# Local attention as 64 queries by 128 keys on two row tiles, softmax handed on for eight heads at once, norms in bursts of four

## The chip, the core and the metric

One Trainium2 chip (trn2), one of its cores. The metric is the time of one launch on the device in microseconds (us); lower is better. The engines of a core run their own instruction streams side by side and meet only at semaphores: PE (TensorE, matrix products), DVE (VectorE), ACT (ScalarE), POOL (GpSimd) and SP (SyncE, which issues the DMAs here). On one engine instructions start in the order in which they are written, so an instruction that waits holds back everything behind it.

## What is computed

A decoder layer on 16 sequences of 256 tokens, 128 features: three residual steps, each on a normalised input. The first two (a masked linear attention and a cross-attention over 1601 context tokens) are not touched except in their norms. The third is a block of depth 2 of local attention and a gated unit:

```python
def _layer(x, wqkv, qs, ksc, wo, lg, lb, w1, b1, w2, b2):
    h = shift_token(x)
    q, k, v = split(h @ wqkv)                 # 8 heads of 64
    q = l2norm(q) * qs; k = l2norm(k) * ksc
    q, k = rotary_xpos(q, k)
    o = local_attention(q, k, v)              # WINDOW = 64
    x = x + o @ wo
    h = shift_token(x)
    h = (h - mu) / jnp.sqrt(var + 1e-05) * lg + lb
    h = h @ w1 + b1
    a, g = jnp.split(h, 2, axis=-1)
    return x + (a * gelu(g)) @ w2 + b2
# local_attention: block w of 64 queries sees the keys of blocks w - 1 and w
mask = (i < j) | (i > j + WINDOW) | (j == -1)
attn = softmax(where(mask, -max, 8 * q @ k.T)); out = attn @ v
```

So each query has at most 65 keys, and each block of 64 queries needs 128 keys.

## The kernel before

Activations stay in SBUF transposed (128 features by 4096 tokens: `xT`, `zT`, `hs`), all in fp32. The program is a row of blocks with a barrier between them: norm `n1`, `retention`, norm `n2`, `cross_attention`, norm `n3`, then for each of the two layers `local_attention` (tags `l0`, `l1`), norm (`m0`, `m1`) and `gated_unit`.

**The norm** (`layer_norm`, L59) works through eight chunks of 512 tokens. PE makes the mean by a product with a matrix of 1/128, DVE subtracts it (L204), ACT squares (L229), PE makes the variance (L113), ACT forms exp(-0.5 ln(var)) for four chunks at once (Ln at L220, Exp at L232), DVE refines it with one Newton step in three operations (L174 to L179), PE spreads it over the partitions (`widen`, L141) and DVE multiplies (L210, L212). Between the variances of the second group PE does two filler products (`keep_warm`).

**Local attention** (`local_attention`, L777) goes over the 16 sequences x. One call of `turn(n, u)` per engine handles one sequence in six units s (`UNIT`, L786): two units of four heads for queries 0 to 127 (keys 0 to 127) and four units of two heads for queries 128 to 255 (keys 64 to 255, so 192 keys a head). A unit runs: `score` on PE (L955), `mask` on DVE (L1077, adds the window and takes the row maximum; `neg_top`, L1083, scales it), `exps` on ACT (L1183, one instruction per head with the row sum), `invert` and `norm` on DVE (L1090, L1096), `turn_over` on PE (L964, transposes), `copy` on ACT (L1191), `value` on PE (L978). The units are staggered by `ahead`: in one slot PE scores unit s+3, DVE masks unit s+2, ACT does the exponentials of unit s+1, DVE normalises unit s, PE transposes unit s-1 and multiplies unit s-2 by the values. `sim`, `probT`, `top` and `pss` exist twice, `prob` once per unit. Between the units every engine has work for the next sequences: q and k of x+2 (`project_qk` L921, `copy_qk` L1147, `squares` L1153, `straight_part` L1040, `sums` L1034, and on POOL `turn_halves` L876, `join` L884, `scale_keys` L892), the inverse norms of q and k by an integer start and three Newton steps on DVE (L1054 to L1065), the transposes `flip` (L941) and copies `place` (L1169) and `place_keys` (L1027) of x+1, its values (`project_v` L931, `copy_v` L1158 on ACT), and the output of x-1 (`copy_out` L1175, `project_out` L989, `add` L1104). The token shift is two DVE copies (L1020, L1021). The order on each engine is that in which its `turn` is written.

## Time and profile before

| | us |
|---|---|
| median of 3 runs | 2253.29 (2249.87 to 2253.87) |
| the profiled execution | 2256.39 |
| its span, first to last instruction | 2254.6 |
| in it the body of local attention `l0`, first mask to last addition | 430 |
| in it the norm `m0` | 31 |

Over the span PE is busy for 2007.2 us (89%), ACT for 1631.0 (72%), DVE for 1304.6 (58%) and POOL for 512.4 (23%); the mean granted clock of PE is 0.921 of full speed. In a timeline row the columns are start, duration, engine, line, operation, output<-inputs with their shapes, count, and in brackets the idle time of the engine ahead of it and what ended it. A matmul in fp32 leaves two records, so that x8 is four matmuls; a transpose leaves one. `x2` behind a row is a run of two instructions. In a windows row the columns are the stretch, its length, and the busy time of PE, PE's weight loads, DVE, ACT and POOL with their counts, the granted clock of PE, the DMA share and GB/s.

### The profile page before, as it was taken

To read this page: it belongs to the slowest core of one execution; us is meant where nothing else is said; L and a number is where in the kernel's file an instruction comes from. 1 tells how busy PE (TensorE), PEld (TensorE's weight loads), DVE (VectorE), ACT (ScalarE), POOL (GpSimd) and SP (SyncE) were. 2 spreads that over 40 slices of the span, in tenths; PEclk is the share of its full clock that TensorE was granted. 3 is DMA by queue.
4 is the path that set the end of the run, shared out by engine and by line. 5 is a ranking of instruction groups with operands and counts; after the bars stand their busy time and mean duration, and the time that the engine had idled before them with its cause. 6 is when DMAs were issued, how large, how long until landed. Compare 5 with 4: busy or idle time off the path is not lost. (4 is left out here: it accounts for less than half of the span.)

```text
span 2254.6 us, 68002 instructions
## 1 busy us (share of the span) xinstructions
PE 2007.2 (89%) x27900; PEld 1250.2 (55%) x27900; DVE 1304.6 (58%) x3762; ACT 1631.0 (72%) x2732; POOL 512.4 (23%) x357
## 2 busy tenths in 40 slices
PE   8888999999999999999868888888886888888988
PEld 5764555555555555555346556666334566566633
DVE  4445333333333333330379998997537999998754
ACT  4333799999899999999547777777434777777743
POOL 1004000000000000000255555552005555555200
PEclk9997899999999999999868888889996888888999
DMA  1001111111111111110200000000000000000000
GB/s 50 3 3 55 64 57 62 52 53 60 52 52 56 58 52 63 52 37 3 85 1 1 0 0 0 0 0 1 0 0 0 1 1 0 0 0 0 0 5 33
DMA packets 32077, 57.06 MB, mean 25 GB/s; under 512 B 5328, under 2 KB 26704, under 8 KB 31824
## 3 DMA queue, kind: packets, MB, share of 16 engines
q1 hardware_dynamic: 31824, 53.34, 6.8%
q8 instruction: 201, 3.29, 0.6%
q14 instruction: 52, 0.43, 0.1%
HBM read 21.35 MB, written 2.10 MB: 10 GB/s over the span
## 5 line engine op out<-in xcount | busy, mean ns | idle before, releaser
L672 ACT ACTIVATE x_probs<-x_pss 128x1024 f32<-128x1024 f32 x832 | 806.6, 1021 | 52.5 <-PE x_pss L593 37.7
L607 PE MATMUL x_acc<-x_probs,x_v 128*32 128x256 f32 x6656 | 437.9, 381 | 0.0
L593 PE MATMUL x_pss<-x_qx,x_kx 32*128 32x256 bf16 x9984 | 350.0, 271 | 11.0 <-ACT x_probs L672 4.2
L593 PEld LDWEIGHTS x_pss<-x_qx,x_kx 32*128 32x128 bf16 x9984 | 222.3, 93 | 198.2 <-ACT x_probs L672 181.4
L1183 ACT ACTIVATE prob<-l_sim,l_neg_top,l_inv_norm 128x192 f32<-128x192 f32 (+1 forms) x512 | 259.9, 509 | 90.0 <-DVE l_neg_top L1083 88.9
L876 POOL TENSOR_TENSOR l_turned_half<-l_raw,l_tabB 128x512 f32<-128x512 f32 x128 | 223.6, 1768 | 445.5 <-ACT l_raw L1147 445.5
L955 PE MATMUL l_pss<-l_kT,qz 128*128 128x192 f32 (+1 forms) x1024 | 206.7, 339 | 114.1 <-DVE l_top L1077 114.1
L955 PEld LDWEIGHTS l_pss<-l_kT,qz 128*128 128x128 f32 x1024 | 166.3, 210 | 178.7 <-DVE l_top L1077 151.2
L607 PEld LDWEIGHTS x_acc<-x_probs,x_v 128*32 128x32 f32 x6656 | 206.5, 110 | 92.9 <-issue 8.7
L719 DVE COPY x_vnext<-x_psp 128x128 f32<-128x128 f32 (+1 forms) x199 | 59.2, 298 | 317.4 <-PE x_psp L571 312.1
L648 POOL COPY x_zq<-zT 128x256 f32 (+1 forms) x15 | 6.0, 401 | 771.0 <-PE x_psp L578 690.4
L884 POOL TENSOR_TENSOR l_direct<-l_direct,l_turned_half 128x1024 f32<-128x1024 f32 x64 | 160.0, 2500 | 5.0
L1169 ACT ACTIVATE qz<-l_psqk 64x512 f32<-64x512 f32 x128 | 75.8, 592 | 114.5 <-PE l_psqk L941 113.0
L1096 DVE TENSOR_TENSOR prob<-prob,l_inv_total 128x384 f32<-128x384 f32 (+1 forms) x192 | 155.2, 808 | 5.6
L978 PE MATMUL l_pso<-l_probT,l_vt 128*64 128x128 f32 x1536 | 140.2, 307 | 0.2
L921 PE MATMUL l_psqk<-w_wqkv,shifted 128*128 128x512 f32 x256 | 131.4, 638 | 10.0 <-DVE shifted L1021 5.1
L1077 DVE CUSTOM_DVE_ANT_0 l_sim<-l_pss,w_window 128x192 f32<-128x192 f32 (+1 forms) x512 | 139.2, 316 | 0.4
L964 PE MATMUL l_pst<-w_identity,prob 128*128 128x128 f32 x768 | 129.3, 296 | 2.6 <-ACT l_probT L1191 2.3
L941 PE MATMUL l_psqk<-w_identity,l_direct 128*128 128x128 f32 x512 | 100.8, 361 | 32.5 <-POOL l_direct L892 29.9
L1191 ACT ACTIVATE l_probT<-l_pst 128x512 f32<-128x512 f32 x192 | 112.8, 587 | 18.6 <-PE l_pst L964 17.8
L978 PEld LDWEIGHTS l_pso<-l_probT,l_vt 128*64 128x64 f32 x1536 | 89.3, 148 | 53.6 <-issue 53.0
L964 PEld LDWEIGHTS l_pst<-w_identity,prob 128*128 128x128 f32 x768 | 105.0, 155 | 9.5 <-issue 3.6
(178 smaller groups left out, 2948.5 us busy)
## 6 DMA issues: line engine op xcount, KB each, us to landing
x_kx<-x_kp SPq DMA_DIRECT2D x96, 208.0 KB, 2.3
x_cT<-in_context SPq DMA_DIRECT2D x16, 832.0 KB, 5.8
x_qx<-x_qp SPq DMA_DIRECT2D x48, 192.0 KB, 2.3
xT<-in_x SPq DMA_DIRECT2D x8, 256.0 KB, 5.1
out_x<-xT SPq DMA_DIRECT2D x8, 256.0 KB, 2.1
w_wqkv<-in_f_wqkv SPq DMA_DIRECT2D x2, 768.0 KB, 4.8
w_w<-in_f_w SPq DMA_DIRECT2D x2, 384.0 KB, 3.4
w_wo<-in_f_wo SPq DMA_DIRECT2D x2, 256.0 KB, 4.9
```

The lines of the kernel that those rows point to most:

```text
L593: ins = pe.matmul(pss[bank(k, 2 * p + r // 2)][:, r % 2, e, :], kx[par][rows, g, j * P:(j + 1) * P], qx[par][rows, g, a * S:(a + 1) * S], ...
L607: ins = pe.matmul(acc[32 * r:32 * r + 32, 0:S], v[:, j, g, r, :], probs[SLOT[p]][r // 2][:, r % 2, e, :], start=(u == 0), stop=(u == UNITS ...
L672: act.activation(probs[SLOT[p]][y][:, :, :, :], pss[bank(k, 2 * p + y)][:, :, :, :], ACT.Sigmoid, scale=HD ** -0.5).then_inc(weighed, 1)
L876: pool.tensor_tensor(heads(turned_half[t][:, :, lo:lo + FD // 2]), heads(raw[t][:, :, frm:frm + FD // 2]), table(tabB, t, lo, lo + FD // 2 ...
L884: pool.tensor_tensor(direct[u][t][:, :, :], direct[u][t][:, :, :], turned_half[t][:, :, :], ALU.add).then_inc(joined, 1)
L921: ins = pe.matmul(psqk[:, m * FH:(m + 1) * FH, :], hs[u][:, t * P:(t + 1) * P], w["wqkv"][:, m * INNER:(m + 1) * INNER], start=True, stop= ...
L955: ins = pe.matmul(scores_of(pss[s % 2], s)[:, m, :], qz[u][:, h, blk * P:(blk + 1) * P], kT[u][:, h // 2, lo:hi], start=True, stop=True)
L964: ins = pe.transpose(pst[:, m * P:(m + 1) * P], prob[s][:, m * P:(m + 1) * P], w["identity"][:, :])
L978: ins = pe.matmul(pso[64 * (h % 2):64 * (h % 2) + 64, h // 2, blk * P:(blk + 1) * P], vt[u][:, j, h * FD:(h + 1) * FD], probT[s % 2][:, at ...
L1077: ins = dve.tensor_tensor_reduce(out=scores_of(sim[r], s)[:, m, :], in0=scores_of(pss[r], s)[:, m, :], in1=w["window"][:, blk, lo:hi], sca ...
L1096: dve.tensor_tensor(probs_of(s), probs_of(s), inv_total[s % 2][:, 0:nh].unsqueeze(2).broadcast_to([P, nh, hi - lo]), ALU.mult).then_inc(no ...
L1183: ins = act.activation(probs_of(s)[:, m, :], scores_of(sim[r], s)[:, m, :], ACT.Exp, bias=neg_top[r][:, m:m + 1], scale=inv_norm[u][:, blk ...
```

## The change

Local attention has a new unit of work: a *half* b of a sequence, with all eight heads. Half 0 is queries 0 to 127 with keys 0 to 127. Half 1 is queries 128 to 255 as two blocks of 64 queries, each with its own 128 keys, so every softmax row has 128 columns. A sequence has two halves where it had six units.

- PE: scores contract over 64 rows instead of 128 with half of them zero: heads in pairs (e = 0, 1) on partitions 0 to 63 and 64 to 127, into two banks `pss[e]`. Half 0 has 8 such products, half 1 has 16 of 64 queries each. Transposes fall from 24 to 16 per sequence. `value` has 8 products of 128 columns and 16 of 64; the values of tokens 64 to 191 come from a copy `vmid`.
- SP: the token shift and `vmid` are DMAs now (four per sequence, 64 partitions each).
- DVE: `mask`, `norm` (with the reciprocal in it) and `neg_top` take eight heads at once; `copy_v` moves here from ACT; the inverse norm is a floor (`floor_of`), then three small operations on a start value from ACT.
- ACT: `roots` (Ln, Exp of 128x32), one `place_queries` per tile for two halves before. `exps` runs all eight heads of a half.
- The staggering by `ahead` is gone: every engine runs the two halves in the order written in its `turn(x)`.
- Norms: squares have eight tiles, six means before the first variances, the four variances of a group in one burst without filler, one Newton operation less (a factor -0.5 moved into `pick`), and the ACT table set with both Ln and Exp loaded once.

The diff, cut to its core (the four `turn(x)` in it are those of POOL, PE, DVE and ACT, in this order; `later(x, 2)` is the sequence two after x):

```diff
+            def variances(g):
+                pe.wait_ge(square_ready, base + 4 * g + 4)
+                for c in range(4):
+                    ins = pe.matmul(var[g][32 * c:32 * c + 32, :], ones_mean[:, 0:32], square[4 * g + c][:, :],
+                                    start=True, stop=True)
+                ins.then_inc(var_ready, 1)
...
-            for n in range(5):
+            for n in range(6):
                 mean_of(n)
-            for n in range(4):
-                variance(n)
-            for n in range(5, NCH):
+            variances(0)
+            for n in range(6, NCH):
                 mean_of(n)
-            keep_warm(WARM, wide[0])
-            for n in range(4, NCH):
-                variance(n)
-                keep_warm(2, wide[0])
-            for n in range(4):
-                widen(n)
-            keep_warm(WARM, mean[0])
-            for n in range(4, NCH):
-                widen(n)
+            variances(1)
+            keep_warm(WARM)
+            widen(0)
+            keep_warm(WARM)
+            widen(1)
...
-                done = (run * NG + g) * 3
+                done = (run * NG + g) * 2
                 dve.wait_ge(guess_ready, (run * NG + g) * 2 + 2)
                 dve.scalar_tensor_tensor(rsquare[g][:, :], var[g][:, :], eps[:, 0:1], rsquare[g][:, :],
                                          ALU.add, ALU.mult).then_inc(newton, 1)
                 dve.wait_ge(newton, done + 1)
-                dve.tensor_scalar(rsquare[g][:, :], rsquare[g][:, :], -0.5, 1.5, ALU.mult, ALU.add).then_inc(newton, 1)
-                dve.wait_ge(newton, done + 2)
-                dve.tensor_tensor(rstd[g][:, :], rsquare[g][:, :], rstd[g][:, :], ALU.mult).then_inc(newton, 1)
+                dve.scalar_tensor_tensor(rstd[g][:, :], rsquare[g][:, :], 3.0, rstd[g][:, :],
+                                         ALU.subtract, ALU.mult).then_inc(newton, 1)
...
+            def guess(g):
+                act.wait_ge(var_ready, run * NG + g + 1)
                 act.activation(rstd[g][:, :], var[g][:, :], ACT.Ln, bias=eps[:, 0:1]).then_inc(log_ready, 1)
-            act.activation(early[:, :], eps[:, :], ACT.Ln)
-            for g in range(NG):
-                for n in range(4 * g, 4 * g + 4):
-                    if n >= 4:
-                        act.wait_ge(var_ready, base + n - 3)
-                    act.wait_ge(centered, base + n + 1)
-                    act.activation(square[n % 4][:, :], dst[:, at[n]], ACT.Square).then_inc(square_ready, 1)
-                log(g)
                 act.wait_ge(log_ready, run * NG + g + 1)
                 act.activation(rstd[g][:, :], rstd[g][:, :], ACT.Exp, scale=-0.5).then_inc(guess_ready, 1)
                 act.wait_ge(guess_ready, (run * NG + g) * 2 + 1)
                 act.activation(rsquare[g][:, :], rstd[g][:, :], ACT.Square).then_inc(guess_ready, 1)
+            act.preload_act_table_set("natural_log_exp_and_others")
+            for n in range(6):
+                square_of(n)
+            guess(0)
+            for n in range(6, NCH):
+                square_of(n)
+            guess(1)
...
-    UNIT = [(0, (0, 1, 2, 3)), (0, (4, 5, 6, 7)), (1, (0, 1)), (1, (2, 3)), (1, (4, 5)), (1, (6, 7))]
-    KEYS = [(0, P), (WINDOW, S)]
-    NEWTON = 12
+def local_attention(nc, tag, zT, w, hs):
+    KEYS = [[(0, P, 0, P)], [(WINDOW, WINDOW + P, 0, WINDOW), (P, S, WINDOW, P)]]
...
+        @block.sync
+        def _(sp):
+            def shift(n):
+                if n >= 4:
+                    sp.wait_ge(v_projected, 2 * n - 6)
+                sp.dma_start(hs[n % 4][0:64, :], zT[0:64, n * S:(n + 1) * S]).then_inc(landed[n % 4], 16)
+                sp.dma_start(hs[n % 4][64:P, 1:S], zT[64:P, n * S:(n + 1) * S - 1]).then_inc(landed[n % 4], 16)
+            def middle(n):
+                sp.wait_ge(v_ready, 2 * n + 2)
+                if n >= 2:
+                    sp.wait_ge(valued, 2 * n - 2)
+                sp.dma_start(vmid[n % 2][0:64, :], vt[n % 2][64:P, 0, :]).then_inc(mid_landed[n % 2], 16)
+                sp.dma_start(vmid[n % 2][64:P, :], vt[n % 2][0:64, 1, :]).then_inc(mid_landed[n % 2], 16)
+            for n in range(4):
+                shift(n)
+            for n in range(B):
+                middle(n)
+                if n + 4 < B:
+                    shift(n + 4)
+            for u in range(2):
+                sp.wait_ge(mid_landed[u], B // 2 * 32)
...
+            def turn(x):
+                for t in range(2):
+                    turn_halves(later(x, 2), t)
+                    join(later(x, 2), t)
+                for t in range(2):
+                    scale_keys(later(x, 2), t)
...
                     if t == 0:
-                        pe.wait_ge(shifted, 2 * n + 2)
-                        at_least(pe, placed, 4 * n)
-                        at_least(pe, placed_k, 2 * n)
+                        pe.wait_ge(landed[r], 32 * (q + 1))
+                        at_least(pe, raw_ready, 2 * n)
+                        at_least(pe, placed_q, 2 * n - 2)
+                        at_least(pe, placed_k, 2 * n - 2)
...
-                    for m, h in enumerate(heads):
-                        ins = pe.matmul(scores_of(pss[s % 2], s)[:, m, :], qz[u][:, h, blk * P:(blk + 1) * P],
-                                        kT[u][:, h // 2, lo:hi], start=True, stop=True)
+                        at_least(pe, masked, 2 * n)
+                    for p in range(PH):
+                        for lo, hi, first, last in KEYS[b]:
+                            for e in range(2):
+                                rows = slice(64 * e, 64 * e + 64)
+                                ins = pe.matmul(pss[e][first:last, p, :],
+                                                qT[r % 2][rows, p, b * P + first:b * P + last],
+                                                kT[r % 2][rows, p, lo:hi], start=True, stop=True)
                     ins.then_inc(scored, 1)
...
+                    pe.wait_ge(normed, 2 * n + b + 1)
+                    at_least(pe, copied, 2 * n + b)
+                    for m in range(FH):
+                        ins = pe.transpose(pst[:, m, :], prob[b][:, m, :], w["identity"][:, :])
                     ins.then_inc(turned, 1)
...
+            def turn(x):
+                project_qk(later(x, 2), 0)
+                project_out(later(x, -1))
+                project_qk(later(x, 2), 1)
+                turn_over(x, 0)
+                score(x, 1)
+                value(x, 0)
+                flip(later(x, 1), 0)
+                project_v(later(x, 1), 0)
+                flip(later(x, 1), 1)
+                turn_over(x, 1)
+                project_v(later(x, 1), 1)
+                score(later(x, 1), 0)
+                value(x, 1)
...
+            def copy_v(x, t):
+                if exists(x):
+                    n, r, _ = x
+                    dve.wait_ge(v_projected, 2 * n + t + 1)
+                    dve.tensor_copy(vt[r % 2][:, t, :], psvy[:, :]).then_inc(v_ready, 1)
...
-                    own.step(dve.tensor_scalar(x, x, 1e-24, None, ALU.max))
-                    own.wait()
-                    own.step(dve.tensor_scalar(a.bitcast(I32), x.bitcast(I32), 1, None, ALU.logical_shift_right))
...
-                    own.step(dve.tensor_scalar(y.bitcast(I32), a.bitcast(I32), -1.0, float(0x5f3759df), ALU.mult, ALU.add))
...
+            def mask(x, b):
...
+                    c = 2 * n + b
+                    dve.wait_ge(scored, c + 1)
+                    at_least(dve, exped, c - 1)
...
+                    ins.then_inc(masked, 1)
+                    dve.wait_ge(masked, c + 1)
+                    dve.wait_ge(newton, 4 * n + 4)
+                    dve.scalar_tensor_tensor(neg_top[b][:, :], top[b][:, :], -1.0, inv_norm[r % 2][:, b, 0:FH],
+                                             ALU.mult, ALU.mult).then_inc(negated, 1)
...
+            def turn(x):
+                mask(x, 0)
+                add(later(x, -1))
+                straight_part(later(x, 2), 0)
+                norm(x, 0)
+                mask(x, 1)
+                sums(later(x, 2), 0)
+                straight_part(later(x, 2), 1)
+                copy_v(later(x, 1), 0)
+                place_keys(later(x, 1), 0)
+                sums(later(x, 2), 1)
+                norm(x, 1)
+                floor_of(later(x, 2))
+                place_keys(later(x, 1), 1)
+                copy_v(later(x, 1), 1)
+                inverse_norms(later(x, 2))
...
+            def roots(x):
+                if exists(x):
+                    n, _, _ = x
+                    act.wait_ge(newton, 4 * n + 1)
+                    act.activation(root[:, :, :], sumsq[:, :, :], ACT.Ln).then_inc(rooted, 1)
+                    act.wait_ge(rooted, 2 * n + 1)
+                    act.activation(root[:, :, :], root[:, :, :], ACT.Exp, scale=-0.5).then_inc(rooted, 1)
...
+            def exps(x, b):
+                if exists(x):
+                    n, r, _ = x
+                    c = 2 * n + b
+                    act.wait_ge(negated, c + 1)
+                    at_least(act, turned, c - 1)
+                    for head in range(FH):
+                        ins = act.activation(prob[b][:, head, :], sim[b][:, head, :], ACT.Exp,
+                                             bias=neg_top[b][:, head:head + 1], scale=inv_norm[r % 2][:, b, head:head + 1],
+                                             accum_out=total[b][:, head:head + 1])
+                    ins.then_inc(exped, 1)
...
+            def turn(x):
+                exps(x, 0)
+                copy_qk(later(x, 2), 0)
+                squares(later(x, 2), 0)
+                copy(x, 0)
+                copy_qk(later(x, 2), 1)
+                exps(x, 1)
+                copy_out(x, 0)
+                place_queries(later(x, 1), 0)
+                squares(later(x, 2), 1)
+                place_queries(later(x, 1), 1)
+                copy(x, 1)
+                roots(later(x, 2))
+                copy_out(x, 1)
+            act.preload_act_table_set("natural_log_exp_and_others")
```

On PE, inside the loop over sequences of local attention, from the transposes of one unit to the next round of the same work. Before, scores (`l_pss`) of a later unit stand ahead of each unit's transposes (`l_pst`):

```order
L941 MATMUL l_psqk<-w_identity,l_direct 128x128 x8
L955 MATMUL l_pss<-l_kT,qz 128x192 x2
L964 MATMUL l_pst<-w_identity,prob 128x128 x4
L978 MATMUL l_pso<-l_probT,l_vt 64x128 x4
L921 MATMUL l_psqk<-w_wqkv,shifted 128x512 x2
L989 MATMUL l_psvy<-l_oT,w_wo 128x256 x4
L955 MATMUL l_pss<-l_kT,qz 128x128 x4
L964 MATMUL l_pst<-w_identity,prob 128x128 x4
```

The same engine in the changed kernel, sequence 0, where no output projection comes between (the last row is half 0 of the next sequence):

```order
L915 MATMUL l_psqk<-w_wqkv,shifted 128x512 x4
L966 MATMUL l_pst<-w_identity,l_prob 128x128 x8
L955 MATMUL l_pss<-l_kT,l_qT 64x128 x16
L983 MATMUL l_pso<-l_probT,l_vt 64x128 x8
L939 MATMUL l_psqk<-w_identity,l_direct 128x128 x8
L926 MATMUL l_psvy<-w_wqkv,shifted 128x512
L939 MATMUL l_psqk<-w_identity,l_direct 128x128 x8
L966 MATMUL l_pst<-w_identity,l_prob 128x128 x8
L926 MATMUL l_psvy<-w_wqkv,shifted 128x512
L955 MATMUL l_pss<-l_kT,l_qT 128x128 x8
```

The scores of the next half (`l_pss`) stand behind the transposes of this half (`l_pst`), twice a sequence; before they were three units ahead.

On ACT in the same loop, before, from the projection copy of x+2 to the copy of its second tile: units of two heads with other work between them.

```order
L1147 ACTIVATE l_raw<-l_psqk 128x1024
L1153 ACTIVATE l_square<-l_raw 128x1024
L1183 ACTIVATE prob,l_total<-l_sim,l_neg_top,l_inv_norm 128x192 x2
L1191 ACTIVATE l_probT<-l_pst 128x512
L1183 ACTIVATE prob,l_total<-l_sim,l_neg_top,l_inv_norm 128x192 x2
L1147 ACTIVATE l_raw<-l_psqk 128x1024
```

And in the changed kernel, one whole turn:

```order
L1171 ACTIVATE l_prob,l_total<-l_sim,l_neg_top,l_inv_norm 128x128 x8
L1131 ACTIVATE l_raw<-l_psqk 128x1024
L1138 ACTIVATE l_square<-l_raw 128x1024
L1181 ACTIVATE l_probT<-l_pst 128x1024
L1131 ACTIVATE l_raw<-l_psqk 128x1024
L1171 ACTIVATE l_prob,l_total<-l_sim,l_neg_top,l_inv_norm 128x128 x8
L1162 ACTIVATE l_oT<-l_pso 128x4x128
L1154 ACTIVATE l_qT<-l_psqk 128x4x128
L1138 ACTIVATE l_square<-l_raw 128x1024
L1154 ACTIVATE l_qT<-l_psqk 128x4x128
L1181 ACTIVATE l_probT<-l_pst 128x1024
```

The copy of the projection of x+2 (`l_raw`) now follows all eight exponentials of half 0, and its second square (`l_square`) stands behind the exponentials of half 1 and two copies.

## Rows read from the trace of the kernel before

**Rows 1.** Windows: busy times in the body of local attention and in a norm.
```profile
1151.00:1581.00 430.00, 363.02 (x2202) 263.29 (x2200) 375.35 (x1209) 314.65 (x790) 215.15 (x120) 0.87 0.00 0
1581.00:1612.00 31.00, 25.44 (x96) 10.60 (x96) 20.79 (x47) 13.83 (x19) 0.00 (x0) 0.98 0.00 1
```
**Rows 2.** Timeline, DVE: the same operation in two sequences running.
```profile
1312.91 0.42 DVE L1104 TENSOR_TENSOR zT<-l_psvy,zT 128x256 f32 x1
...
1340.20 0.41 DVE L1104 TENSOR_TENSOR zT<-l_psvy,zT 128x256 f32 x1
```
**Rows 3.** Timeline, DVE: first mask and last addition of layer 0.
```profile
1151.46 0.28 DVE L1077 CUSTOM_DVE_ANT_0 l_sim<-l_pss,w_window 128x128 f32<-128x128 f32 x1
...
1580.87 0.42 DVE L1104 TENSOR_TENSOR zT<-l_psvy,zT 128x256 f32<-128x256 f32 x1 [5.96 <-PE l_psvy L989]
```
**Rows 4.** Timeline, DVE: mask of four heads, scaled maxima, q and k work.
```profile
1315.70 0.28 DVE L1077 CUSTOM_DVE_ANT_0 l_sim<-l_pss,w_window 128x128 f32<-128x128 f32 x1
...
1316.65 1.37 DVE L1083 SCALAR_TENSOR_TENSOR l_neg_top<-l_top,l_inv_norm 128x4 f32<-128x4 f32 x1
1317.94 1.21 DVE L1040 TENSOR_TENSOR l_direct<-l_raw,l_tabA 128x1024 f32<-128x1024 f32 x1
1319.08 1.21 DVE L1034 TENSOR_REDUCE l_sumsq<-l_square 128x16 f32<-128x1024 f32 x1
...
1325.36 0.16 DVE L1083 SCALAR_TENSOR_TENSOR l_neg_top<-l_top,l_inv_norm 128x4 f32<-128x4 f32 x1
```
**Rows 5.** Timeline, POOL, the same stretch.
```profile
1315.43 2.57 POOL L884 TENSOR_TENSOR l_direct<-l_direct,l_turned_half 128x1024 f32<-128x1024 f32 x1
1317.96 3.55 POOL L876 TENSOR_TENSOR l_turned_half<-l_raw,l_tabB 128x512 f32<-128x512 f32 x2
...
1327.53 2.49 POOL L892 TENSOR_TENSOR l_direct<-l_direct,l_inv_norm 128x512 f32<-128x512 f32 x2 [3.56 <-DVE l_inv_norm L1065]
```
**Rows 6.** Timeline, ACT: copy, square, the first of four exponentials, next work.
```profile
1315.40 1.02 ACT L1147 ACTIVATE l_raw<-l_psqk 128x1024 f32<-128x1024 f32 x1
1316.46 1.06 ACT L1153 ACTIVATE l_square<-l_raw 128x1024 f32<-128x1024 f32 x1
...
1318.06 0.49 ACT L1183 ACTIVATE prob<-l_sim,l_neg_top,l_inv_norm 128x128 f32<-128x128 f32 x1
...
1319.98 0.57 ACT L1158 ACTIVATE l_vt<-l_psvy 128x512 f32<-128x512 f32 x1
```
**Rows 7.** Timeline, PE, at the full clock: scores, transposes, a value projection.
```profile
1315.88 1.16 PE L955 MATMUL l_pss<-l_kT,qz 128*128 128x128 f32 x8
1316.88 0.60 PE L964 MATMUL l_pst<-w_identity,prob 128*128 128x128 f32 x4
...
1318.00 1.12 PE L931 MATMUL l_psvy<-w_wqkv,shifted 128*128 128x512 f32 x2
```
**Rows 8.** Timeline, PE, at the low clock: transposes; two 512-column products, four scores.
```profile
1326.82 1.06 PE L964 MATMUL l_pst<-w_identity,prob 128*128 128x128 f32 x4
...
1144.34 3.75 PE L921 MATMUL l_psqk<-w_wqkv,shifted 128*128 128x512 f32 x4 [1.34 <-ACT qz L1169]
1147.88 1.92 PE L955 MATMUL l_pss<-l_kT,qz 128*128 128x128 f32 x8
```
**Rows 9.** Timeline, PE, in `retention`: 16 matmuls on tiles of 32 rows.
```profile
99.58 1.12 PE L296 MATMUL r_sc<-r_qm,r_k 32*64 32x256 f32 x32
```
**Rows 10.** Windows: granted clock around PE's idle time, one turn later.
```profile
1349.00:1351.00 2.00, 0.15 (x1) 0.00 (x0) 1.97 (x2) 0.60 (x1) 2.00 (x1) 1.00 0.00 0
1351.00:1352.00 1.00, 0.00 (x0) 0.00 (x0) 1.00 (x6) 0.00 (x0) 0.25 (x1) 0.65 0.00 0
1352.66:1358.00 5.34, 5.34 (x24) 4.31 (x24) 4.92 (x16) 2.62 (x9) 2.49 (x2) 0.50 0.00 0
1358.00:1360.00 2.00, 1.51 (x11) 1.21 (x12) 1.93 (x8) 1.79 (x5) 0.00 (x0) 0.97 0.00 0
```
**Rows 11.** Timeline of the norm `m0`, ACT: a table load between Ln and Exp.
```profile
1602.56 1.28 ACT L232 ACT_TABLE_LOAD   x1
```

525 lines of the change are left out of this document (204 added, 321 removed).

## Prediction, made before the changed kernel ran

> **What bounds the kernel now.** I read the windows by stage first, then the timeline of each engine over one sequence in the middle of local attention, then the granted clock around PE's longest idle time. Nearly everything the change touches lies in the two blocks of local attention. In the body of `l0` (430 us) DVE is busy for 375 us, PE for 363, ACT for 315 and POOL for 215 [rows 1]. The same addition (L1104) comes round every 27.3 us [rows 2], and from the first mask to the end of the last addition it is 429.8 us for 16 sequences [rows 3]. `l1` looks the same. At 87% DVE is the bound, and it is a bound by amount: the six staggered units always leave it something to do. So two questions decide the change. How much work is left on each engine, and does the new order still let them work side by side?
>
> **Amount of work.** DVE loses a good deal per sequence: four of six `neg_top`, four reciprocals, six of the nine Newton operations, the two shift copies and a fifth of the softmax columns (2048 for 2560). It gains two copies of values, and 16 masks of 128 columns stay. By the durations below some 15.5 us are left of 23.4 (375 over 16): masks 3.8, `straight_part` 2.4, sums 2.4, norms 2.5, four copies of 512 columns 2.8 (an estimate), the rest 1.5. ACT loses half of the `place` work, the value copies and columns of the copies; PE loses eight transposes and columns of scores and values. By share I put neither above 18 us a sequence at the full clock, and POOL keeps its 13.4. If amount still ruled, a sequence would take some 20 us. It doesn't, by the order.
>
> **The order: one closed chain.** In the changed `turn(x)` of PE, the scores of half 1 stand behind `turn_over(x, 0)`, and the scores of half 0 of x+1 behind `turn_over(x, 1)` (L1000, L1001 and L1006 to L1008 of the changed file; the second `order` piece shows it). A transpose waits for the normalised probabilities, these for the exponentials, these for the mask of all eight heads, and the mask for the scores. So mask, exponentials, norm, transposes and scores of the next half follow one another with nothing of another half beside them, twice a sequence. The period is the sum of the chain, plus what other work stands in it. I follow it from the moment when the scores of half 0 are there (time 0).
>
> Half 0:
> - DVE is free at 0.35 (an estimate: the last of three small operations of `inverse_norms` behind `copy_v`). Mask: four heads took 0.95 us from the first start to that of `neg_top`, so eight take 1.9: 2.25 [rows 4].
> - `neg_top` took 0.16 us once and 1.37 us in the other case: it began at 1316.65 while a POOL operation ran from 1315.43 to 1318.00, and ended with it [rows 4, 5]. So it is held until POOL's current instruction ends. Here POOL does `scale_keys` then (2.49 us for two, starting when the inverse norms are ready), so it is held to 2.85 and ends at 3.0: 0.6 us of port wait.
> - Exponentials: four took 1.92 us to the start of the next work, so eight 3.85 us, with the last row sum 3.95: 6.95 [rows 6].
> - ACT's `copy_qk` of x+2 follows, 1.02 us [rows 6]: 7.95. DVE has `straight_part` of x+2 ahead of `norm(x, 0)`, and it waits for that copy. It takes 1.21 us [rows 4]: 9.15. These 2.2 us are not work of the softmax at all; they stand in the chain by the order alone.
> - Reciprocal 0.15 and norm: 1024 columns with two SBUF operands, as `straight_part`, so 1.1 us. POOL starts `turn_halves` together with `straight_part`. The pair took 3.55 us, of which 1.1 is waiting for DVE, so 1.25 us each [rows 5]. The norm is held behind the first: to 10.4, done at 11.5. Port wait 1.1.
> - Eight transposes at 0.60 us for four [rows 7]: 12.7.
> - 16 scores on tiles of 64 rows and 64 columns. The bounds are wide: four 128-column scores take 1.16 us [rows 7], so one after the other 16 take 4.2 to 4.6; in `retention` 16 matmuls of 256 columns on 32-row tiles took 1.12 us [rows 9], which only works with many at once. With half the columns but half as many tiles I take 1.05: 13.75.
>
> Half 1:
> - Mask 1.9: 15.65. POOL has done the held second `turn_halves`, `join` (to 15.15) and is in the first `turn_halves` of the second tile, to 16.4. `neg_top` ends at 16.55: 0.75 us of port wait.
> - Exponentials 3.95: 20.5. Now DVE has `sums(x+2, 1)` ahead of `norm(x, 1)`, and its square stands on ACT behind `copy_out` and `place_queries`: twice 0.57 and 1.06 [rows 6], so 22.7. Sums 1.21 [rows 4]: 23.9. Reciprocal and norm 1.25: 25.15, POOL idle by then.
> - PE has run out of work at about 17 and waits more than four us for `flip(x+1, 1)`, which needs `place_queries`. Before, the granted clock was 1.00 at the start of an idle time of 3.5 us, 0.65 in its second half, 0.50 (1.2 GHz of 2.4) for the 5.3 us of work after it and about 1 again behind these [rows 10]. So the end of this half runs at the low clock: eight transposes 2.1 us (1.06 for four), `project_v` 1.9 (half of 3.75), and the scores of x+1: eight, in pairs, like four alone, 1.92 at the low clock [rows 8]; I take 1.5, as the clock should rise within them. 30.6.
>
> So I expect **30.6 us per sequence for 27.3**. In it 2.45 us are port waits and 2.15 the low clock (0.9 + 0.8 + 0.45); without both the chain is 26.0.
>
> Two notes bear on this. Of the port waits, which the traces show on their own [rows 4, 5], the Trainium skill (GPSIMD Engine Reference, Key points) says as much: it has GpSimd sharing its SBUF interfaces with VectorE operations that have two SBUF inputs or run in a 2-port mode; it gives no length, and the rows do. Of the 1.05 us for scores, the Trainium skill (TensorEngine Tiling (Array Packing)) counts two independent tiles at 64 by 128 and four at 64 by 64. By that page 16 scores in four tiles and 8 in two are both four deep, as I took them, which speaks for the change; by the serial end of the rows the period would be some 5 us longer.
>
> **Sum over the program.** First sequences: the fill. Two tiles are projected in the same order, the inverse norm is shorter, the shift comes by DMA: 2 us less by my estimate. Last ones: turn 14 has no work of x+2 (1.02 + 1.21 + 1.1 + 1.06 + 1.21 + 0.75 = 6.4 less), and the last takes some 25 us to its addition. So the body is 14 x 30.6 + 24.2 + 25 = 477.6 against 429.8, which is +47.8, with the fill +45.8 a layer and +92 for both. One us of period is worth 30 us of time.
>
> The norms: 31 us for `m0` [rows 1]. Of four table loads three go, but only that behind the second Ln stands on the path, 1.28 us [rows 11]; the second Newton operation and the filler go; but the burst of four variances begins only when all squares are there, and stands ahead of the last two means. I take 1.6 us each, 8 for five, between 0 and 15. The DMAs of the shift are issued two sequences ahead, and `vmid` has most of a turn; both are hidden by the 30 us of a turn, and would cost about 2 us a turn if they weren't.
>
> 2256.4 + 92 - 8 = 2340 for a profiled execution; that of before lay 3 us above the median of its runs, so **2337 us**.
>
> **The rivals.**
> - *One of the two surcharges fails to come.* Without port waits (POOL's operations fall between DVE's) 30 x 2.45 less: 2263. With the full clock throughout 30 x 2.15 less: 2272. Against the first: in the traces the waits recur in the same places each turn. Against the second: rows 10.
> - *The low clock throughout.* If PE's 3 us of idle time ahead of `project_qk(x+2, 1)` (about 5 to 8) also drops the clock, transposes and scores of half 0 cost 1.8 us more: 2391; if `project_out` is then late as well, 2430. For it: PE has two idle times a turn. Against it: a clock that is low fills the first of them with work.
> - *Faster: the chain without surcharges.* 26.0 us, below the 27.3 of before; 2199. It decides at a period of 27.8: below that the kernel is faster. It needs `neg_top` and `norm` to meet POOL idle all three times and the clock to stay up over four us of idle time. If in addition I have misread the order and halves overlap, the time heads to 2100.
> - *The score tiles don't overlap*: 5 us more a turn, about 2490.
>
> **How the numbers follow.** Forecast 0.47; one surcharge missing 0.2; low clock 0.17; faster 0.12; serial tiles 0.04. The range holds 2255 to 2400: it leaves out the faster case, the serial tiles and the upper end of the low clock. Measured against the median, 0.2% is about what runs of this kernel can tell. Faster 0.14 (the faster case and a little of the second), within 0.2% 0.04, slower 0.82.
>
> **What would show it.** In the trace of the changed kernel the addition (L1097) should recur every 30 to 31 us; DVE's share of the body should fall from 87% to 50 to 60%, port waits included; its idle time should be charged to the exponentials and to the squares and `l_raw` of ACT; ACT's to `l_neg_top`; PE's to `l_prob`. `l_neg_top` (L1079) should last far over 0.16 us on average, `l_prob` (L1089) about 2 us in half 0 and 1.1 in half 1, the transposes 1.2 in half 0 and 2.1 in half 1. The forecast is wrong if DVE or PE is over 80% busy in the body, or if scores of a half start ahead of the norm of the one before.

## Result and the profile after

The changed kernel takes 2288.15 us (median of 4 runs, 2285.82 to 2290.26) against 2253.58 us for the kernel before beside it: a ratio of 1.0145, interval 1.0109 to 1.0181. It is slower by 35 us, where 84 were forecast. The profiled execution took 2287.79 us.

First the page after (busy time, share), then the windows of the body of `l0` and of the norm `n3`; they answer to [rows 1].

```profile
PE 1849.5 (81%) x28076; PEld 1108.7 (48%) x28076; DVE 1045.3 (46%) x2984; ACT 1486.5 (65%) x2521; POOL 483.7 (21%) x351
```

```profile
1123.00:1586.00 463.00, 299.37 (x2315) 200.90 (x2313) 244.60 (x827) 250.22 (x690) 196.25 (x115) 0.82 0.06 13
1070.37:1091.05 20.68, 17.09 (x80) 7.78 (x80) 13.17 (x20) 9.89 (x15) 1.24 (x4) 1.00 0.71 217
```

DVE fell from 375 to 245 us in the body, and yet the body is 33 us longer. No engine is busy for more than 65% of it (PE): the time is in the waiting. In `l1` the body is 36 us longer (466.3 for 430.0). Now DVE's timeline over one turn, for [rows 2, 4] (half 1, half 0, half 1 of the next sequence):

```profile
1333.58 0.42 DVE L1097 TENSOR_TENSOR zT<-l_psvy,zT 128x256 f32 x1 [2.58 <-PE l_psvy L993]
...
1343.46 0.77 DVE L1079 SCALAR_TENSOR_TENSOR l_neg_top<-l_top,l_inv_norm 128x8 f32<-128x8 f32 x1
...
1350.13 1.22 DVE L1034 TENSOR_REDUCE l_sumsq<-l_square 128x16 f32<-128x1024 f32 x1 [2.43 <-ACT l_square L1138]
...
1351.50 1.23 DVE L1089 TENSOR_TENSOR l_prob<-l_prob,l_inv_total 128x1024 f32<-128x1024 f32 x1
...
1360.57 0.17 DVE L1079 SCALAR_TENSOR_TENSOR l_neg_top<-l_top,l_inv_norm 128x8 f32<-128x8 f32 x1
...
1363.48 0.42 DVE L1097 TENSOR_TENSOR zT<-l_psvy,zT 128x256 f32 x1 [2.74 <-PE l_psvy L993]
...
1367.01 2.05 DVE L1089 TENSOR_TENSOR l_prob<-l_prob,l_inv_total 128x1024 f32<-128x1024 f32 x1
...
1373.13 0.76 DVE L1079 SCALAR_TENSOR_TENSOR l_neg_top<-l_top,l_inv_norm 128x8 f32<-128x8 f32 x1
```

and PE's over the same turn, for [rows 7, 8]:

```profile
1349.25 1.94 PE L939 MATMUL l_psqk<-w_identity,l_direct 128*128 128x128 f32 x8 [4.52 <-ACT l_qT L1154]
1352.78 1.97 PE L966 MATMUL l_pst<-w_identity,l_prob 128*128 128x128 f32 x8 [1.59 <-DVE l_prob L1089]
1354.54 1.91 PE L926 MATMUL l_psvy<-w_wqkv,shifted 128*128 128x512 f32 x2
1356.38 2.08 PE L955 MATMUL l_pss<-l_kT,l_qT 64*128 64x128 f32 x16
...
1365.66 3.62 PE L915 MATMUL l_psqk<-w_wqkv,shifted 128*128 128x512 f32 x4 [2.33 <-ACT l_raw L1131]
1369.12 1.09 PE L966 MATMUL l_pst<-w_identity,l_prob 128*128 128x128 f32 x8
1370.14 1.10 PE L955 MATMUL l_pss<-l_kT,l_qT 64*64 64x128 f32 x32
```

What to see: the addition is 29.90 us apart here and 29.59 on average (24 turns, 28.5 to 30.8; before it was 27.3 in every such turn). In half 1 the norm (1351.50) stands behind the sums, these wait 2.43 us for the square, and PE does its next four groups at the low clock behind 4.52 us of idle time: the granted clock is 0.50 from 1349 to 1358.5. In half 0 the norm lasts 2.05 us for 1.23, and the transposes start as it ends.

This is one of two kinds of turn. In the other (two of twelve here) `project_qk(x+2, 1)` takes 2.4 to 2.8 us, and the transposes and scores of half 0 run at the low clock behind it (granted clock 0.50 from 1219 to 1225), here PE some 140 us earlier:

```profile
1217.40 2.43 PE L915 MATMUL l_psqk<-w_wqkv,shifted 128*128 128x512 f32 x4 [2.70 <-ACT l_raw L1131]
1220.86 1.97 PE L966 MATMUL l_pst<-w_identity,l_prob 128*128 128x128 f32 x8 [1.03 <-DVE l_prob L1089]
1222.76 1.99 PE L955 MATMUL l_pss<-l_kT,l_qT 64*64 64x128 f32 x32
```

I cut the turn in two at the ends of `neg_top`: from half 0 to half 1 of the same sequence (**0 to 1**), and on to half 0 of the next (**1 to 0**). The means over twelve turns of layer 0 serve every kernel below; in layer 1 of the changed kernel they are 13.79 (four turns of 15.0) and 15.89.

| kernel | 0 to 1 | 1 to 0 | total time |
|---|---|---|---|
| predicted | 13.55 | 17.05 | 2337 |
| changed kernel | 13.49 (13.2, two of 15.0) | 16.02 | 2288 |
| DVE order | 12.18 | 13.71 | 2184 |
| GpSimd cut | 11.95 | 16.00 | 2229 |
| idle products (wide) | 13.20 | 15.88 | 2262 |
| DVE order and idle products (wide) | 11.31 | 12.54 | 2129 |
| DVE and TensorE order | 11.35 | 16.84 | 2250 |
| and ScalarE order | 11.31 | 20.52 | 2355 |

### The profile page after: what moved, and what is told of

It reads as the page before. It is cut to its first block and busy times, and to the rows that moved or that the text cites. A ratio compares the mean times of both kernels' runs of the same rounds, so it can differ in the third digit from the quotient of the medians.

```text
span 2286.0 us, 66815 instructions
## 1 busy us (share of the span) xinstructions
PE 1849.5 (81%) x28076; PEld 1108.7 (48%) x28076; DVE 1045.3 (46%) x2984; ACT 1486.5 (65%) x2521; POOL 483.7 (21%) x351
## 5 line engine op out<-in xcount | busy, mean ns | idle before, releaser
L653 ACT ACTIVATE x_probs<-x_pss 128x1024 f32<-128x1024 f32 x832 | 806.4, 1021 | 51.0 <-PE x_pss L574 34.9
L574 PE MATMUL x_pss<-x_qx,x_kx 32*128 32x256 bf16 x9984 | 348.4, 270 | 13.5 <-issue 5.7
L1171 ACT ACTIVATE l_prob<-l_sim,l_neg_top,l_inv_norm 128x128 f32<-128x128 f32 x512 | 245.3, 480 | 96.5 <-DVE l_neg_top L1079 96.5
L1181 ACT ACTIVATE l_probT<-l_pst 128x1024 f32<-128x1024 f32 x64 | 65.5, 1023 | 210.8 <-PE l_pst L966 210.8
L966 PE MATMUL l_pst<-w_identity,l_prob 128*128 128x128 f32 x512 | 105.1, 372 | 102.5 <-DVE l_prob L1089 102.5
L939 PEld LDWEIGHTS l_psqk<-w_identity,l_direct 128*128 128x128 f32 x512 | 73.1, 174 | 170.5 <-issue 139.5
L1073 DVE CUSTOM_DVE_ANT_0 l_sim<-l_pss,w_window 128x128 f32<-128x128 f32 x512 | 113.0, 286 | 91.0 <-issue 91.0
L966 PEld LDWEIGHTS l_pst<-w_identity,l_prob 128*128 128x128 f32 x512 | 83.7, 193 | 145.7 <-DVE l_prob L1089 145.7
L888 POOL TENSOR_TENSOR l_direct<-l_direct,l_inv_norm 128x512 f32<-128x512 f32 x64 | 67.2, 1070 | 247.8 <-DVE l_inv_norm L1062 247.6
L1041 DVE TENSOR_TENSOR l_direct<-l_raw,l_tabA 128x1024 f32<-128x1024 f32 x64 | 82.2, 1285 | 81.2 <-ACT l_raw L1131 81.2
L1034 DVE TENSOR_REDUCE l_sumsq<-l_square 128x16 f32<-128x1024 f32 x64 | 77.6, 1213 | 68.1 <-ACT l_square L1138 68.1
L1089 DVE TENSOR_TENSOR l_prob<-l_prob,l_inv_total 128x1024 f32<-128x1024 f32 x64 | 101.6, 1587 | 2.2
```

What stands on the lines that cost most here:

```text
L574: ins = pe.matmul(pss[bank(k, 2 * p + r // 2)][:, r % 2, e, :], kx[par][rows, g, j * P:(j + 1) * P], qx[par][rows, g, a * S:(a + 1) * S], ...
L653: act.activation(probs[SLOT[p]][y][:, :, :, :], pss[bank(k, 2 * p + y)][:, :, :, :], ACT.Sigmoid, scale=HD ** -0.5).then_inc(weighed, 1)
L939: ins = pe.transpose(psqk[:, 2 * p:2 * p + 2, :].rearrange("p h d -> p (h d)"), direct[r % 2][t][:, 2 * p:2 * p + 2, :].rearrange("p h d - ...
L966: ins = pe.transpose(pst[:, m, :], prob[b][:, m, :], w["identity"][:, :])
L1041: dve.tensor_tensor(heads(direct[r % 2][t][:, :, :]), heads(raw[t][:, :, :]), table(tabA, t, 0, FD), ALU.mult).then_inc(straight, 1)
L1073: ins = dve.tensor_tensor_reduce(out=sim[b][:, head, :], in0=pss[head % 2][:, head // 2, :], in1=w["window"][:, b, :], scale=1.0, scalar=N ...
```

## The experiments

### The norms and the attention, each alone

`n_norms` is the kernel before with the new `layer_norm` (and its `pick`); `a_oldnorms` the changed kernel with the old one.

> The kernel before with the new layer norm alone (bursts of four, two steps of refinement); the attention is untouched. From the trace of the changed kernel I read the five norms as about 28 us shorter together, most of it in the stretches in which variance products and keep-warm products no longer alternate. Theory (the norms gained that much on their own): 2253.6 - 28, so 2220 to 2232 us. Rival (my prediction's price of 1.6 us a norm was right and the rest belongs to the attention or to chance): 2242 to 2250 us.

Measured: 2225.12 us, ratio 0.9882 (0.9846 to 0.9919), 28 us less than before, as the theory had it.

> The changed kernel with the old layer norm put back; the new attention alone. Theory (two independent parts: norms -28 us, attention body +33 us and fill -4 us per layer): 2288 + 28, so 2310 to 2322 us. Rival (norms worth 8 us, attention less dear than the two bodies show): 2292 to 2300 us. If the two parts add, this kernel's distance from the changed one equals that of the kernel before with the new norm from the kernel before, to within 4 us.

Measured: 2316.88 us, ratio 1.0269 (1.0244 to 1.0294), again as the theory had it: 29 us more than the changed kernel, and 61 (by the ratio) to 64 (by the medians) more than the kernel before. The parts add: attention +61 to +64, norms -28. From the first mean to the last multiplication the five norms of the changed kernel's trace are 5.7, 7.0, 7.6, 3.3 and 5.2 us shorter (`n1`, `n2`, `n3`, `m0`, `m1`), 28.8 together. Where a norm got shorter shows best in `n3`, which gained most: 28.3 us before and 20.7 after. ACT's timeline from the table load of the first group, before, and then of the second group, after:

```profile
1096.40 1.28 ACT L232 ACT_TABLE_LOAD   x1
...
1098.89 2.17 ACT L229 ACTIVATE n_square<-zT 128x512 f32<-128x512 f32 x4
1101.08 1.28 ACT L220 ACT_TABLE_LOAD   x1
1106.08 0.69 ACT L220 ACTIVATE n_rstd<-n_var,eps 128x512 f32<-128x512 f32 x1 [3.71 <-PE n_var L113]
```

```profile
1079.36 1.13 ACT L199 ACTIVATE n_square<-zT 128x512 f32<-128x512 f32 x2
1081.68 0.69 ACT L203 ACTIVATE n_rstd<-n_var,eps 128x512 f32<-128x512 f32 x1 [1.19 <-PE n_var L92]
```

and PE's, the third and fourth of the four variances before with the filler between them, and all four after:

```profile
1103.38 1.05 PE L113 MATMUL n_var<-n_square,ones_mean 128*32 128x512 f32 x2
1104.35 0.71 PE L147 MATMUL n_wide<-ones_mean 128*128 128x128 f32 x4
1104.99 1.04 PE L113 MATMUL n_var<-n_square,ones_mean 128*32 128x512 f32 x2
```

```profile
1080.55 1.06 PE L92 MATMUL n_var<-n_square,ones_mean 128*32 128x512 f32 x8 [1.47 <-ACT n_square L199]
```

From the last square to Ln it was 5.0 us, in which PE alternated the variances with the filler `keep_warm(2)`, 1.6 us a pair. Now it is 1.2: the filler is gone, and four variances in one burst take 1.06 us, where one alone took 1.04. No run separates the two. The last square itself ends 3.2 us sooner after the norm's start (10.1 for 13.3): 1.3 of it is the table load in the first guess, 1.0 the two squares that now stand ahead of that guess. Before, this could not have helped: PE was busy with `keep_warm(8)` until 1100.14, and the first of the four squares was ready 0.6 us before that. The rest, 0.6, is the end of the norm, so what I had priced, the load behind the second Ln and the Newton step, brought no more than that in `n3`. I had taken the filler as something that fills idle time; it stood in the chain.

### Order on VectorE

```diff
                 add(later(x, -1))
-                straight_part(later(x, 2), 0)
                 norm(x, 0)
+                straight_part(later(x, 2), 0)
...
-                sums(later(x, 2), 1)
                 norm(x, 1)
+                sums(later(x, 2), 1)
```

> The changed kernel with two pairs exchanged on VectorE alone: norm of half 0 ahead of the straight part of sequence x+2, and norm of half 1 ahead of sums(x+2, 1). TensorE's order stays. Theory (the closed chain through VectorE and TensorE): in half 1 the norm starts at the exps' end instead of behind square and sums, about 2.6 us earlier, but TensorE's flip and product of v behind copy_qk then end last, so 1.0 to 2.0 us a turn is gained there; in half 0 the norm gives its 1.7 us up to project_qk(x+2, 1), which stands ahead of the transposes on TensorE and is no earlier, so nothing. 1 us of a turn is 30 us of time: 2228 to 2258 us. Rival A (the port and the amounts of work set the turn, not the order): within 6 us of 2288. Rival B (both waits of the norm are on the path alone): 3.5 to 4 us a turn, 2168 to 2183 us.

Measured: 2183.58 us, ratio to before 0.9676 (0.9651 to 0.9701); 105 us less than the changed kernel, with the same instructions. That is rival B, whose time ended at 2183: both waits of the norm were on the path. I had argued that half 0 could gain nothing, since `project_qk(x+2, 1)` at the low clock ended with the norm (1369.28 and 1369.06 above). That was one turn. In six of the first ten full turns of layer 0 of the changed kernel that product took 1.98 us, and there the norm alone ended last. With the norm early, 0 to 1 is 11.3 in the five turns of twelve with a product of 1.98 us, and 12.6 to 12.9 in those where it takes 2.4 to 3.6. In DVE's timeline the norm now starts as the exponentials end, and the straight part takes GpSimd's contention instead of it:

```profile
1291.21 0.20 DVE L1087 RECIPROCAL l_inv_total<-l_total 128x8 f32<-128x8 f32 x1 [1.55 <-ACT l_prob L1171]
1291.45 1.22 DVE L1089 TENSOR_TENSOR l_prob<-l_prob,l_inv_total 128x1024 f32<-128x1024 f32 x1
1292.59 2.29 DVE L1041 TENSOR_TENSOR l_direct<-l_raw,l_tabA 128x1024 f32<-128x1024 f32 x1
```

### GpSimd cut

GpSimd's operations in local attention keep one head of 16; the rotation of the others is left out. One of them:

```diff
-                                           heads(raw[t][:, :, frm:frm + FD // 2]),
+                                           raw[t][:, 0, frm:frm + FD // 2],
```

> The changed kernel with GpSimd's operations in the local attention cut to one head of 16 each (the rotation of the others is left out), so that GpSimd has almost no time on the port that it shares with VectorE. Theory as predicted (port waits of VectorE on the path, 2.45 us a turn): 2215 us. Theory as the changed kernel's trace reads now (neg_top held 0.6 us in half 1; the norm's 0.8 us in half 0 lie beside project_qk at the low clock, on which the transposes wait too): 0.6 us a turn, 2262 to 2275 us. Rival (the port costs nothing on the path): within 5 us of 2288.

Measured: 2229.34 us, 59 less than the changed kernel; 1.65 us a turn. Nearest is the price of the prediction (2.45 a turn), not my later reading (0.6). All of it is in 0 to 1 (13.5 to 11.95), where `neg_top` falls by 0.57 and the norm by 0.8; most of the 0.2 us that are left is in the two turns at the low clock, 12.7 and 12.8 for 15.0. DVE's norm in that stretch, then PE:

```profile
1325.50 1.25 DVE L1089 TENSOR_TENSOR l_prob<-l_prob,l_inv_total 128x1024 f32<-128x1024 f32 x1
```

```profile
1324.15 1.98 PE L915 MATMUL l_psqk<-w_wqkv,shifted 128*128 128x512 f32 x4 [2.58 <-ACT l_raw L1131]
1326.81 1.09 PE L966 MATMUL l_pst<-w_identity,l_prob 128*128 128x128 f32 x8 [0.68 <-DVE l_prob L1089]
```

### The clock

Idle products behind `project_out` and behind `project_v(x+1, 0)`: 9 and 17 of 128 columns, or 2 and 4 of 512 (`_wide`); with the DVE order 14 and 17, or 3 and 4.

```diff
                 project_out(later(x, -1))
+                fill(x, 9)
...
                 project_v(later(x, 1), 0)
+                fill(x, 17)
```

> The changed kernel with idle products (identity by identity into the transposes' bank, the sums of nothing that is read) on TensorE in its two longest gaps: 9 behind project_out, 17 behind the first product of v; every order stays. In the changed kernel's trace flip, 8 transposes, the product of v and 16 scores behind the gap in half 1 take 1.94, 1.97, 1.91 and 2.08 us at the low clock, where the same take 1.09, 1.09, 1.02 and 1.16 us at the full one. Theory (the chain waits for three of these four, and for project_qk behind the other gap: 3.62 against 1.96 us): 2.5 to 3.5 us a turn less, 30 turns: 2183 to 2213 us. Rival (these stand beside other work, the time is the order's and VectorE's): 2275 to 2292 us.

> As the changed kernel with idle products, but in 2 and 4 products of 512 columns instead of 9 and 17 of 128, so TensorE's program grows by 6 instructions a turn and not 26. In the trace with 26, TensorE stood 3.9 us before project_qk(x+2, 0) with nothing that the profile shows as a cause, in one turn of four (turns of 33 to 35 us), and the clock fell behind it; where that did not happen, turns were down to 27.2 us. Theory (the loop's jump back waits for code, the more so the longer the program; the clock itself costs 1.5 to 2.3 us a turn): 2288 - 45 to 70, so 2218 to 2243 us, and no turn above 31 us. Rival (the stall has another cause): turns of 33 us remain, 2245 to 2260 us.

> The exchanged order on VectorE (norm of each half ahead of the straight part and the sums, 2184 us) with the idle products, 14 behind project_out and 17 behind the product of v. In the trace of the exchanged order alone TensorE idles 3.1 us before project_qk(x+2, 1), which then takes 2.96 us for 1.96, and 4.2 us before the flip of half 1, behind which flip, transposes and product of v take 1.97, 1.92 and 1.82 us for about 1.1 each. Theory (both the order and the low clock are on the chain and their gains add in most part): 1.0 + 1.6 to 2.5 us a turn less, so 2080 to 2110 us. Rival (with the norm early, the copy of q and the sums end last in half 1, so the clock no longer counts): 2165 to 2185 us.

> The exchanged order on VectorE with idle products of 512 columns, 3 and 4 a turn for 14 and 17 of 128. The trace of the narrow ones has turns of 23.8 us, and two of 29.3 and 30.7 in the second layer. Theory (code after the jump): these two go, 12 us less: 2115 to 2128 us. Rival: 2130 to 2140 us with both long turns.

Measured: alone 2251.64 (narrow) and 2261.75 (wide), so 37 and 26 us less than the changed kernel where 75 to 105 and 45 to 70 were expected. On top of the DVE order 2132.65 and 2128.52, 51 and 55 less. Both expectations for the clock alone were too high, and so was the first one for both together (2080 to 2110). PE in the wide kernel shows why:

```profile
1327.60 1.09 PE L939 MATMUL l_psqk<-w_identity,l_direct 128*128 128x128 f32 x8 [1.05 <-ACT l_qT L1160]
1331.17 1.09 PE L966 MATMUL l_pst<-w_identity,l_prob 128*128 128x128 f32 x8 [2.48 <-DVE l_prob L1095]
1332.10 1.74 PE L926 MATMUL l_psvy<-w_wqkv,shifted 128*128 128x512 f32 x2
1333.77 2.06 PE L955 MATMUL l_pss<-l_kT,l_qT 64*128 64x128 f32 x16
```

The flip is fast again, but the norm behind the sums leaves PE idle for 2.48 us more, and the scores end at the low clock all the same. With the norm early that gap goes, and the granted clock is 1.00 over 200 us of the body: 26 + 105 = 131 us alone, 160 together. The order held the clock down, and kept the idle products from paying.

The narrow kernels had two long turns in one of the two layers (33.1 and 34.9 us; 29.3 and 30.7 with the DVE order), four turns apart, as long as one pass of the loop. PE in one of them:

```profile
1296.82 0.29 PE L983 MATMUL l_pso<-l_probT,l_vt 128*64 128x64 f32 x4
1301.00 2.11 PE L915 MATMUL l_psqk<-w_wqkv,shifted 128*128 128x512 f32 x3 [3.89 <-issue]
```

With 6 or 7 more instructions a turn instead of 26 or 31 no idle time of that kind is left (the longest turn is 29.8, and 25.2 with the DVE order). Transfers of the first instruction queue fall from 231 to 208. But the gain of 12 us that I expected with the DVE order came as 4, which is within the runs' scatter, and for the clock alone the wide kernel is slower, not faster (2261.75, above both ranges), though its stalls are gone: the narrow one has turns of 27.2 us that the wide one has but once. Why is open.

### The order on TensorE, and on ScalarE

On top of the DVE order:

```diff
                 project_out(later(x, -1))
-                project_qk(later(x, 2), 1)
                 turn_over(x, 0)
                 score(x, 1)
+                project_qk(later(x, 2), 1)
                 value(x, 0)
                 flip(later(x, 1), 0)
                 project_v(later(x, 1), 0)
-                flip(later(x, 1), 1)
                 turn_over(x, 1)
+                flip(later(x, 1), 1)
```

> The changed kernel with the same two pairs exchanged on VectorE, and on TensorE project_qk(x+2, 1) moved behind the scores of half 1, and flip(x+1, 1) behind the transposes of half 1. Theory (the closed chain): both waits of the norm now leave the path: 1.7 us in half 0 and 2.6 us in half 1, so a period of about 25.3 us for 29.5, and 2150 to 2175 us. Rival A (amounts of work or the low clock set it): above 2240. Rival B (the projection of q and k, moved behind the scores, starts the chain of square, sums, rotation late and this ends last instead): 2185 to 2235 us.

Measured: 2249.50 us, 66 more than with the DVE order alone; the theory missed. The time lies in rival A's range. The amounts of work can't be the cause, since they are those of the kernel of 2184 us; the low clock has a share, which no run of this order with idle products separates. Rival B, the projection moved too late, is seen in the trace, but is too small alone. 0 to 1 is 11.35 on average (11.2 to 11.5), as good as with a warm PE, though transposes and scores now run at the low clock behind 4 us of idle time. 1 to 0 pays 3.1 us: ACT, DVE, then PE:

```profile
1313.25 1.02 ACT L1131 ACTIVATE l_raw<-l_psqk 128x1024 f32<-128x1024 f32 x1 [3.97 <-PE l_psqk L915]
1314.17 0.48 ACT L1171 ACTIVATE l_prob<-l_sim,l_neg_top,l_inv_norm 128x128 f32<-128x128 f32 x1
```

```profile
1312.02 0.17 DVE L1079 SCALAR_TENSOR_TENSOR l_neg_top<-l_top,l_inv_norm 128x8 f32<-128x8 f32 x1
...
1318.36 3.02 DVE L1089 TENSOR_TENSOR l_prob<-l_prob,l_inv_total 128x1024 f32<-128x1024 f32 x1
```

```profile
1310.06 3.15 PE L915 MATMUL l_psqk<-w_wqkv,shifted 128*128 128x512 f32 x4
...
1321.43 1.97 PE L966 MATMUL l_pst<-w_identity,l_prob 128*128 128x128 f32 x8 [5.15 <-DVE l_prob L1089]
1323.19 1.91 PE L939 MATMUL l_psqk<-w_identity,l_direct 128*128 128x128 f32 x8
```

The exponentials of half 1 wait 1.98 us here behind `copy_qk`, for a projection that PE does later now, and in this turn at the low clock. That is so in three turns of twelve; in the others they wait 0.6 to 0.8 us, 1.1 on average. That copy starts GpSimd late enough to hold the norm for 1.8 us in every turn (0.8 with the DVE order alone). And `flip(x+1, 1)` now stands between the transposes and the next scores: from the end of the norm to that of the scores it is 5.8 us for 4.9. So three parts of about 1 us each make the 3.1, and the expectation below, written from the one turn, prices the first at 1.95. To take this away I moved one more call, on ACT:

```diff
                 copy(x, 0)
-                copy_qk(later(x, 2), 1)
                 exps(x, 1)
+                copy_qk(later(x, 2), 1)
```

> The order exchanged on both VectorE and TensorE (2249 us), and on ScalarE exps(x, 1) ahead of copy_qk(x+2, 1). In the trace without this third exchange exps(x, 1) waits behind copy_qk, and that for project_qk(x+2, 1), which TensorE now does behind the scores: 1.95 us of every turn; and the norm of half 1 takes 3.02 us for 1.23, since GpSimd's rotation of x+2 falls on it. Theory (ScalarE's queue and what it pushes under the norm undid the gain of the TensorE order): 3 to 4 us a turn less than 2249: 2125 to 2160 us. Rival A (TensorE's order itself costs it, by the low clock behind its longer idle time): 2225 to 2250 us. Rival B (only the 1.95 us come back, the norm stays held): 2180 to 2200 us.

> The three exchanges with idle products of 512 columns, 4 behind project_out and 3 behind the value products, in the two stretches in which TensorE waits for the norm. Theory (behind each of these waits transposes and scores run at the low clock, 0.9 us each dearer, four in a turn, most of it on the chain): 1.5 to 3 us a turn less than without them: 2050 to 2110 us. Rival (the copies of q and k end last there): within 15 us of the kernel without idle products.

Measured: 2354.95 and 2329.45 us; every expectation missed. The exponentials do start at once, but `flip(x+1, 0)` needs the bank that `copy_qk` empties, and on DVE the copies of v and k, which wait for PE's work behind that flip, stand ahead of the norm:

```profile
1306.89 1.22 DVE L1041 TENSOR_TENSOR l_direct<-l_raw,l_tabA 128x1024 f32<-128x1024 f32 x1 [3.77 <-ACT l_raw L1131]
1310.63 0.69 DVE L1027 COPY l_vt<-l_psvy 128x512 f32<-128x512 f32 x1 [2.51 <-PE l_psvy L926]
1311.24 0.68 DVE L1020 COPY l_kT<-l_psqk 128x512 f32<-128x512 f32 x1
1311.83 0.19 DVE L1087 RECIPROCAL l_inv_total<-l_total 128x8 f32<-128x8 f32 x1
```

The last exponential ended at 1305.96, and the norm starts at 1312.06. An order is a statement about all four queues; a call moved in one can hand the wait to another. The idle products, here 4 behind `project_out` and 3 behind `value(x, 0)`, give 26 us, as in the changed kernel.

### The halves apart

A new order on three engines, in which the scores of a half stand ahead of the other half's transposes, and wait only for the mask that used their bank before (PE's in full; each turn has one more product of 128 columns):

```diff
+                score(x, 1)
+                turn_over(later(x, -1), 1)
+                project_qk(later(x, 2), 0)
+                value(later(x, -1), 1)
+                turn_over(x, 0)
+                project_qk(later(x, 2), 1)
+                value(x, 0)
+                project_out(later(x, -1))
+                flip(later(x, 1), 0)
+                project_v(later(x, 1), 0)
+                flip(later(x, 1), 1)
+                score(later(x, 1), 0)
+                project_v(later(x, 1), 1)
```

> The changed kernel with the two halves decoupled by order alone: TensorE scores half 1 first in a turn and turns half 1 of the sequence before over behind it, so that each half's scores stand ahead of the other half's transposes; VectorE masks, normalizes and rotates in the matching order, ScalarE likewise; the scores of half b wait for the mask of half b of the sequence before. One more 128x128 product a turn. Theory (the turn is a closed chain made by the order in which TensorE, VectorE and ScalarE take the two halves; broken, the longest engine is ScalarE with some 17 us a turn plus waits): 21 to 25 us a turn, 2030 to 2155 us. Rival A (the amounts and port waits set it): above 2240 us. Rival B (a new chain of the same length through the new order): 2170 to 2240 us.

Measured: 2165.22 us, ratio 0.9608 (0.9573 to 0.9642), at 25.3 us a turn; between the theory (up to 2155) and rival B (from 2170). The chain is broken where I broke it: `neg_top` of half 1 ends 4.8 us behind that of half 0, where it was 13.5, so its scores no longer wait for the norm of half 0. But PE then waits 3.3 us for a copy that stands on ACT behind the exponentials and `copy_out`:

```profile
1305.11 1.88 PE L915 MATMUL l_psqk<-w_wqkv,shifted 128*128 128x512 f32 x4
1310.32 1.82 PE L985 MATMUL l_pso<-l_probT,l_vt 128*64 128x128 f32 x16 [3.32 <-ACT l_probT L1183]
```

The fastest kernel is the DVE order with wide idle products: 2128.52 us, ratio 0.9425 (0.9385 to 0.9465), 5.7% under the kernel before.

## Why the prediction was right and where it failed

**The mechanism was right.** A kernel with a third less work on DVE became slower since its order closes a chain over the engines. Two exchanged pairs on DVE, no work changed, move the time by 105 us, from slower than before to faster. DVE's share of the body is 53% (50 to 60 predicted), no engine is over 80%, the norm lasts 2.05 and 1.23 us (2 and 1.1 predicted), and the transposes 1.09 and 1.97 (1.2 and 2.1). The idle time is charged only in part as predicted: in the body of `l0` 9 us of DVE's go to the exponentials, 34 to the squares and 31 to `l_raw`, but 91 to PE's products ahead of a copy of v and the addition, and 42 ahead of the masks to no engine; ACT waits 46 us for `l_neg_top` and 105 for the transposes, PE 52 for `l_prob` and 66 for `l_qT`. An engine's longest wait need not be the one on the chain.

What failed are the sizes of two groups of terms, the second half of the turn and the norms: 84 us were forecast and 35 came.

**The first half was right to 0.1 us on average, in part by luck**, 13.49 for 13.55. Ten of twelve turns took 13.2, 0.35 below the sum, and two took 15.0, because transposes and scores ran at the low clock, which only a rival had foreseen (1.8 us, in every turn). In layer 1 the mean is 13.79. Within the half, the 16 scores on four tiles took 1.10 us (1.05 predicted), so the rival of serial tiles is out, and the count of four independent tiles at 64 by 64 that the prediction took from the Trainium skill (TensorEngine Tiling (Array Packing), Tiling Modes) agrees with this trace. The norm's hold was 0.8 for 1.1.

**The second half was 1.03 us too long.** By the means of the twelve turns the failed terms are: `neg_top` of half 0, held to 3.0 by my sum (0.6 us), took 0.2 us, next to no wait (-0.55): in seven turns of twelve `scale_keys` was over before it began, since the inverse norms were ready ahead of the scores' end (by 0.65 us in the turn shown), and in the others it ended with it. Transposes and value projection ended 3.65 us behind the norm, for 4.0 (-0.35). The norm ended 8.49 us behind `neg_top`, for 8.60 (-0.1), and mask with the start of DVE took 2.20 for 2.25. One us a turn over 28 to 30 turns is most of the gap between the forecast +92 and what came, +61 to +64 by the runs. The fill, from the end of `n3` to the first mask, is 31.8 us for 35.5 before, 3.7 less where I took 2. By stages the attention of the profiled execution is 33.2 - 3.7 in layer 0 and 36.3 - 0.8 in layer 1 (there from the end of `m0` to the first mask), together +65; the norms are -29, and the stages that the change doesn't touch came out 5 us shorter, which the runs' scatter allows.

**The norms were the worst term**: 8 us less forecast, with 15 as the bound, and 28 measured. The step that failed is "I take 1.6 us each": 5.6 us each is what the runs show. It left the filler without a price, both the alternation with the variances and what had stood hidden behind it: in `n3` the stretch up to the second Ln is 7.0 us shorter, and the stretch behind it, where both priced terms lie, 0.6.

**The surcharges**: port waits, 2.45 us a turn by my sum, show as 0.04, 0.8 and 0.57 us in the trace (0.6, 1.1 and 0.75 in the sum), and cutting GpSimd gives 1.65. The low clock, 2.15, gives 0.6 us alone and 1.85 once the norm is early. What a turn would be without both in the unchanged order (26.0 by my sum) was not run; each alone gives 27.9 and 29.0. The clock's price is not a constant: it depends on which gaps the order leaves.
